# The place of the products with V in TensorE's order: ahead of or behind the first scores of the next quad

## The chip, the cores and the metric

One NeuronCore of one Trainium2 chip runs the whole kernel. The metric is the device time of one execution in microseconds (us); three runs of the kernel before gave 1180.78, 1182.02 and 1182.41. PE is TensorE, DVE VectorE, ACT ScalarE, POOL GpSimd and SP SyncE.

## The reference

The input x is 16 batches of 512 tokens by 128 channels. A modulation gives six vectors for each batch. For each batch

- h = layernorm(x) (1 + ca) + sa
- attention with 16 heads of width 8, as the reshapes of the reference cut them: scores = Q K^T without scale, softmax over 512 keys, times V; plus h, and normalized over the whole batch
- x2 = x + ga * that
- layernorm of x2, scaled and shifted, through a layer of 8 experts of which each token takes its best 2 (hidden width 256, silu gate), and out = x2 + gb * that.

All is float32. The weights of Q, K and V are drawn eight times larger than usual, so that the softmax needs its maximum taken off.

## The kernel before

The kernel has an attention part (to about 820 us) and an expert part. The change is in the attention part alone, which is software pipelined in stages: stage b (0 to 16) makes pass A for batch b and, beside it, pass B for the batch before and the surroundings of the batches b - 3 to b + 2.

**Quads.** A batch has 64 score tiles, 16 heads by 4 column tiles of 128 tokens, each of 128 x 512. They are made four at a time: quad r (0 to 15) with h = 0 to 3. `pass_a` (line 1989) is one product A(r,h) with bf16 parts of Q and K (48 rows), into one of three PSUM banks in turn; DVE's `maximum` (line 1225) reads the bank and leaves the negative maximum of each query (instruction at line 1235). A(m) waits for the maximum of A(m - 3), the last to use its bank. POOL splits the maxima into bf16 parts (`split_max`, twice a stage), PE turns them, and ACT stores them beside Q, as three more rows.

**Pass B.** `pass_b` (line 2002) makes the same scores once more, transposed and with the maximum taken off by those rows (51 rows), into three other banks; ACT's `exps` (line 1767) takes the exponential into `probs`, eight slots, two quads. B(m) waits for the exponential of B(m - 3). Pass B runs LAG = 12 quads behind pass A: in quad r of stage b it works on quad r + 4 of batch b - 1 for r < 12, and on quad r - 12 of batch b from there.

**Halves of the array.** Heads lie in two halves of the partitions: A(r,h) takes half h % 2, B(r,h) the other one. A(r,h) and B(r,h) are issued one behind the other and use different halves of PE's rows.

**Products with V.** `values` (line 2014), called V here, makes eight instructions (four float32 products, each in two steps) that multiply the four tiles of probabilities of a quad with V and a column of ones, into one bank for four quads. It takes all 128 rows, and four groups of columns. It waits for the quad's exponentials, and every fourth time for ACT's copy of the last four quads (`copy_o`, line 1778). ACT's exponentials of quad j wait for the V of quad j - 2, which used the same slots.

**The order on PE** is written out by hand in `stage` (line 2052): for each quad r and each h, A(r,h), then B(r,h), after h = 1 the fills of the shared bank `misc` that `misc_uses` lists for this quad (turning x, the products for q, k, v, turning the maxima and so on), and at the quad's end the V of the quad before in pass B. PE takes its queue in order, so that a wait holds up all behind it.

**The order on DVE** (`stage`, line 1596, with `side`, line 1518) is the four maxima of a quad with other work put between them: sums and normalization of x2 (quads 0, 1, 3), the reciprocal of the denominators (2), statistics of y (7, 8, 9, 11), the choice of experts (7, 9, 10), positions and a score (13, 14), x2 (end of 15). Batch b - 2 and b - 3 are worked on there, so stage 1 has none of it, and stage 2 only a part.

**POOL** issues the scatters of rows to the experts, four indirect DMAs at a time (`scatter`, line 1049), once early and once late in a stage from stage 3 or 4 on. **SP** issues loads and stores.

Of the kernel before, what the change touches and what calls it, by code (L numbers as in the profile page):

```python
# [16 lines left out]
NB, S, D = 16, 512, 128  # L17
# [10 lines left out]
QUADS = 16  # L28
STEPS = 4 * QUADS
LAG = 12  # L30
# [43 lines left out]
def misc_uses(b):  # L74

    uses = [
        (1, "max_rows", b - 1, 1), (5, "h_turn", b - 3, 0), (7, "logits", b - 3, 0), (13, "pos", b - 3, 0), (8, "mean", b - 2, 0),
        (9, "max_rows", b, 0), (11, "var", b - 2, 0), (15, "z_turn", b - 2, 0),
    ]
    uses += [(q, what, b + 2, 0) for q, what in ((2, "x_turn"), (3, "q"), (4, "k"))]  # L80
    uses += [(0, "v", b + 1, 0)]
    if b == 0:
        uses = [u for u in uses if u[2] == 0]
        uses += [(q, what, 2, 0) for q, what in zip((1, 2, 4), FRONT)]
    if b == NB:
        uses = [u for u in uses if u[1] not in ("z_turn", "max_rows") or u[2] == b - 1]
        uses += [(2, "count", 0, 0), (3, "count", 1, 0)]
    return sorted(u for u in uses if 0 <= u[2] < NB)
# [31 lines left out]
def head(group, h):  # L120

    return h % 2, 2 * group + h // 2

def build(nc, x, wqT, wkT, wvT, w1, b1T, w2, b2T, w3, b3, gate_w, cT, wmod, out):
    ctx = ExitStack()
    with ctx:
# [321 lines left out]
        def has(b, first, last):  # L449

            return not isinstance(b, int) or first <= b <= last

        def later(b, n=1):

            return not isinstance(b, int) or b >= n
# [1478 lines left out]
        def _(pe):  # L1934
# [54 lines left out]
            def pass_a(b, r, h):  # L1989
                g, c = r // 4, r % 4  # L1990
                a, n = head(g, h)
                first = HALF * a
                m = b * STEPS + 4 * r + h
                if r + h == 0:
                    pe.wait_ge(s_q_landed[b % 2], (b // 2 + 1) * LOADS * DMA)
                    pe.wait_ge(s_k_landed[b % 2], (b // 2 + 1) * LOADS * DMA)
                if m >= 3:
                    pe.wait_ge(s_max, m - 2)
                pe.matmul(score_a[m % 3][:], Qt[b % BUFS][first:first + ROWS, n, P * c:P * c + P],  # L1999
                          Kt[b % BUFS][first:first + ROWS, n], start=True, stop=True).then_inc(s_a, 1)  # L2000

            def pass_b(b, j, k):
                g, c = j // 4, j % 4
                a, n = head(g, k ^ 1)
                first = HALF * a
                m = b * STEPS + 4 * j + k
                if j % 8 == 0 and k == 0:
                    pe.wait_ge(s_max_moved, (2 * b + j // 8 + 1) * MOVES * DMA)
                if m >= 3:
                    pe.wait_ge(s_exp, m - 2)  # L2010
                pe.matmul(score_b[m % 3][:], Kt[b % BUFS][first:first + ROWS + PARTS, n, P * c:P * c + P],  # L2011
                          Qt[b % BUFS][first:first + ROWS + PARTS, n], start=True, stop=True).then_inc(s_b, 1)

            def values(b, par, j):

                g, c = j // 4, j % 4
                pe.wait_ge(s_exp, b * STEPS + 4 * j + 4)
                if j == 0:
                    pe.wait_ge(s_v_relaid, b + 1)
                if c == 0 and (g or later(b)):  # L2020
                    pe.wait_ge(s_o, 4 * b + g)
                for h in range(4):
                    a, n = head(g, h)
                    ins = pe.matmul(pv_bank[32 * h:32 * h + 2 * DK, :], Vt[:, par, 4 * (N8 * a + n) + c],  # L2024
                                    probs[:, 4 * (j % 2) + h],
                                    start=(c == 0), stop=(c == 3), tile_position=(0, 32 * h))
                ins.then_inc(s_pv, 1)

            def turn(n):
                pe.wait_ge(s_row_in[n % RING], (n // RING + 1) * DMA)  # L2030
                if n:
                    pe.wait_ge(s_ht_rest, n)
                for t in range(BT):
                    ins = pe.transpose(ht_bank[:, P * t:P * t + P], row_in[n % RING][:, t, 0:D], ident[:])
                ins.then_inc(s_ht, 1)

            def up(n, c):
                u = HC * n + c
                if c == 0:
                    pe.wait_ge(s_ht_rest, n + 1)  # L2040
                    pe.wait_ge(s_w12_cur, n + 1)
                if n:
                    pe.wait_ge(s_hid, u - 1)
                w = w12_cur[n % 2]
                for k, to in enumerate((up_gate[c], up_value[c])):
                    at = slice(HID * k + P * c, HID * k + P * c + P)
                    pe.matmul(to[:], w[:, 0, at], ht_first[n % 2][:], start=True, stop=False)  # L2047
                    pe.matmul(to[:], w[:, 0, at], ht_rest[n % 2][:], start=False, stop=False)  # L2048
                    ins = pe.matmul(to[:], w[:, 1, at], ht_first[n % 2][:], start=False, stop=True)  # L2049
                ins.then_inc(s_up, 1)  # L2050

            def stage(b, par):
                for r in range(QUADS):
                    for h in range(4):
                        if has(b, 0, NB - 1):
                            pass_a(b, r, h)
                        if r < LAG and has(b, 1, NB):
                            pass_b(b - 1, r + QUADS - LAG, h)
                        if r >= LAG and has(b, 0, NB - 1):
                            pass_b(b, r - LAG, h)  # L2060
                        if h == 1:
                            for q, what, ub, g in misc_uses(b):
                                if q == r:
                                    fill(what, ub, g)
                    if b == NB and r == LAG - 2:
                        pe.wait_ge(s_max, NB * STEPS)
                        turn(0)
                    if b == NB and r == LAG - 1:
                        turn(1)
                        up(0, 0)  # L2070
                    if r <= LAG and has(b, 1, NB):
                        values(b - 1, 1 - par, r + QUADS - LAG - 1)
                    if r > LAG and has(b, 0, NB - 1):
                        values(b, par, r - LAG - 1)

            pe.wait_ge(s_const, N_CONST)
            fill("x_turn", 0)
# [5 lines left out]
            for f in range(2):  # L2083
                for what in FRONT:
                    if (what, f) != ("x_turn", 0):
                        fill(what, f)
            pe.wait_ge(s_mod_rows, 1)
            over_stages(pe, stage)

# [73 lines left out]
```

## Time and profile before

| | |
|---|---|
| median of three runs | 1182.02 us (1180.78 to 1182.41) |
| the profiled execution, its own time | 1179.09 us |
| its span in the trace, first to last instruction | 1177.2 us |
| granted TensorE clock, mean of the span | 0.956 of full speed |

The profile is of one execution. Its rows give times in us from the span's start. A row of the timeline stands for one or several instructions of one kind (x2, x8); its second number is the time from the start of the first to the end of the last. Rows of DVE and ACT overlap a little: the next instruction starts before the last has ended. The ends of products on PE are modelled, their starts are recorded. An idle time in brackets is that of the engine before the row, with what ended it.

Stages are counted here by the batch of their pass A. The first maximum of stage 1 starts at 87.25 us, that of stage 2 at 131.70, of stage 9 at 474.37 and of stage 10 at 524.23.

### The profile page before, as it was taken

Reading aid. Unit: us, or ns where it says so; the run is one execution under the profiler, and the core shown is the slowest. Engines: PE = TensorE matmul, PEld = TensorE weight load, DVE = VectorE, ACT = ScalarE, POOL = GpSimd, SP = SyncE. Lnnn points to the kernel's source line nnn. Section 1 sums busy time; section 2 is a strip of 40 time slices with the busy share of each in tenths; the row PEclk is TensorE's granted clock in tenths of the full one; section 3 lists DMA queues with packets and bytes.
Section 4 is the critical chain, followed back from the end, with each engine's and each line's share of the span. In section 5 each row is a group of like instructions: output and inputs, shape, how many; then the busy total and the mean of one; then the engine's idle time right before and its main releaser. Section 6 shows DMA issues by size and latency. Waiting matters only on the chain.

```text
span 1177.2 us, 19321 instructions
## 1 busy us (share of the span) xinstructions
PE 979.1 (83%) x5725; PEld 368.6 (31%) x5725; DVE 927.4 (79%) x2045; ACT 792.2 (67%) x1493; POOL 662.7 (56%) x1033
## 2 busy tenths in 40 slices
PE   4699989989988889889898888888888965898780
PEld 2112222222222222222222222212246643566550
DVE  6799899898989989899998999989655744344566
ACT  2138888788777778778787777877765743566540
POOL 3833135566675666756667565363555665656662
PEclk9999999999999999999999999989699987999995
DMA  9889776575566746576565775332333434344446
GB/s 205 150 133 253 153 158 159 125 142 145 105 160 122 142 137 107 162 116 143 135 123 162 102 143 117 102 82 61 93 100 110 154 109 123 100 135 125 144 154 232
DMA packets 369048, 159.61 MB, mean 136 GB/s; under 512 B 290657, under 2 KB 333553, under 8 KB 365233
## 3 DMA queue, kind: packets, MB, share of 16 engines
q1 hardware_dynamic: 347376, 122.06, 47.4%
q10 hardware_dynamic: 12480, 17.57, 4.6%
q0 software_dynamic: 9088, 18.76, 4.6%
q8 instruction: 46, 0.75, 0.3%
q14 instruction: 58, 0.47, 0.2%
HBM read 87.85 MB, written 71.82 MB: 136 GB/s over the span
## 4 chain that ended last, share of the span: by engine, by line
PE 38%; DVE 18%; issue 15%; POOL 14%; ACT 5%; another core or an unknown queue 3%; SPq 3%; DMA 2%; ACTq 1%; POOLq 0%; DVEq 0%
DVE neg_max L1235 15%; PE bank L2024 10%; PE bank L1999 9%; PE bank L2011 4%; POOL rows_dram L1052 3%; PE bank L2115 2%; PE bank L2049 2%; ACT probs L1774 2%; PE bank L1952 2%; PE bank L2047 2%; PE bank L2048 2%; POOL rows L996 1%; PE bank L2124 1%; PE bank L1955 1%
## 5 line engine op out<-in xcount | busy, mean ns | idle before, releaser
L1235 DVE TENSOR_REDUCE neg_max<-bank 128x1 f32<-128x512 f32 x1024 | 643.1, 681 | 68.4 <-PE bank L1999 59.8
L1774 ACT ACTIVATE probs<-bank 128x512 f32<-128x512 f32 x1024 | 545.4, 606 | 134.7 <-PE bank L2011 113.5
L1999 PE MATMUL bank<-Kt,Qt 48*128 48x512 bf16 x1024 | 348.3, 400 | 67.0 <-DVE neg_max L1235 53.9
L2011 PE MATMUL bank<-Qt,Kt 51*128 51x512 bf16 x1024 | 340.4, 395 | 15.4 <-ACT probs L1774 14.8
L2024 PE MATMUL bank<-probs,Vt 128*16 128x512 f32 x2048 | 277.9, 615 | 0.0
L1126 POOL DMA_INDIRECT y_dram<-y_rows,row_in x156 | 152.8, 980 | 101.4 <-DVE y_rows L1667 60.2
L1999 PEld LDWEIGHTS bank<-Kt,Qt 48*128 48x128 bf16 x1024 | 75.8, 94 | 417.8 <-DVE neg_max L1235 362.9
L1052 POOL DMA_INDIRECT rows_dram<-rows,slot x128 | 127.2, 994 | 45.4 <-issue 33.5
L1902 ACT ACTIVATE probs<-bank,w3b_cur 128x512 f32<-128x512 f32 x78 | 53.6, 688 | 85.7 <-remote 40.7
L1660 DVE SCALAR_TENSOR_TENSOR probs<-bank,w3b_cur,probs 128x512 f32<-128x512 f32 x78 | 58.2, 747 | 54.2 <-ACT probs L1902 35.2
L2011 PEld LDWEIGHTS bank<-Qt,Kt 51*128 51x128 bf16 x1024 | 76.6, 94 | 51.8 <-ACT probs L1774 44.0
L2047 PE MATMUL bank<-ht_first,w_cur 128*128 128x512 f32 x156 | 71.0, 455 | 12.6 <-DVE probs L1660 12.5
L1593 DVE TENSOR_TENSOR ht_rest<-bank,ht_first 128x512 fp32r<-128x512 f32 x39 | 27.0, 691 | 60.0 <-ACT ht_first L1874 39.0
L2115 PE MATMUL bank<-probs,w3b_cur 128*128 128x512 f32 x156 | 73.8, 596 | 0.0
L2048 PE MATMUL bank<-ht_rest,w_cur 128*128 128x512 f32 x156 | 64.0, 410 | 0.0
L2049 PE MATMUL bank<-ht_first,w_cur 128*128 128x512 f32 x156 | 63.5, 407 | 0.0
L2024 PEld LDWEIGHTS bank<-probs,Vt 128*16 128x16 f32 x2048 | 33.7, 94 | 70.6 <-issue 61.9
L2124 PE MATMUL bank<-ident,yt 128*128 128x128 f32 x156 | 25.8, 290 | 32.2 <-issue 18.6
L1783 ACT ACTIVATE o_sb<-bank 128x512 f32<-128x512 f32 x64 | 38.6, 603 | 13.3 <-PE bank L2024 12.6
L988 POOL TENSOR_TENSOR f_scaled<-f_norm,mod_all 128x512 f32<-128x512 f32 x14 | 17.7, 1264 | 50.9 <-DVE f_norm L1321 50.9
L1023 POOL TENSOR_TENSOR hits<-pick 128x32 f32<-128x32 f32 x14 | 3.5, 252 | 74.9 <-DVE pick L1388 74.9
L484 POOL CAST max_parts<-neg_max 128x32 bf16<-128x32 f32 x32 | 6.9, 217 | 61.5 <-DVE neg_max L1235 61.5
(236 smaller groups left out, 1244.2 us busy)
## 6 DMA issues: line engine op xcount, KB each, us to landing
o_dram<-o_sb ACTq DMA_DIRECT2D x64, 256.0 KB, 2.6
row_in<-rows_dram SPq DMA_DIRECT2D x39, 260.0 KB
Qt<-q_dram SPq DMA_DIRECT2D x64, 128.0 KB
Kt<-k_dram SPq DMA_DIRECT2D x64, 128.0 KB
y_in<-y_dram SPq DMA_DIRECT2D x16, 512.0 KB
q_dram<-q_parts SPq DMA_DIRECT2D x48, 128.0 KB, 4.8
k_dram<-k_parts SPq DMA_DIRECT2D x48, 128.0 KB, 5.6
rows_dram<-rows SPq DMA_DIRECT2D x4, 1040.0 KB, 5.3
```

The lines of the kernel that those rows point to most:

```text
L1052: pool.indirect_dma_start(rows_dram, bass.IndirectOffsetOnAxis(ap=slot[:, k, t:t + 1], axis=0), rows[:, f % 2, k, t], None).then_inc(s_sca ...
L1126: pool.indirect_dma_start(y2_dram, bass.IndirectOffsetOnAxis(ap=row_in[n % RING][:, t, AT_TOKEN:AT_TOKEN + 1].bitcast(U32), axis=0), y_row ...
L1235: dve.tensor_reduce(neg_max[:, side, a, col:col + 1], score_a[m % 3][:], AX_X, ALU.max, negate=True).then_inc(s_max, 1)
L1660: dve.scalar_tensor_tensor(hidden[n % 2][:, c], up_value[c][:], w3b_cur[n % 3][:, AT_B2 + c:AT_B2 + c + 1], gate_act[c], ALU.add, ALU.mult ...
L1774: act.activation(probs[:, 4 * (j % 2) + (k ^ 1)], score_b[n % 3][:], ACT.Exp).then_inc(s_exp, 1)
L1999: pe.matmul(score_a[m % 3][:], Qt[b % BUFS][first:first + ROWS, n, P * c:P * c + P], Kt[b % BUFS][first:first + ROWS, n], start=True, stop ...
L2011: pe.matmul(score_b[m % 3][:], Kt[b % BUFS][first:first + ROWS + PARTS, n, P * c:P * c + P], Qt[b % BUFS][first:first + ROWS + PARTS, n], ...
L2024: ins = pe.matmul(pv_bank[32 * h:32 * h + 2 * DK, :], Vt[:, par, 4 * (N8 * a + n) + c], probs[:, 4 * (j % 2) + h], start=(c == 0), stop=(c ...
L2047: pe.matmul(to[:], w[:, 0, at], ht_first[n % 2][:], start=True, stop=False)
L2048: pe.matmul(to[:], w[:, 0, at], ht_rest[n % 2][:], start=False, stop=False)
L2049: ins = pe.matmul(to[:], w[:, 1, at], ht_first[n % 2][:], start=False, stop=True)
L2115: ins = pe.matmul(yt_bank[:], w3b_cur[n % 3][:, D * c:D * c + D], hidden[n % 2][:, c], start=(c == 0), stop=(c == HC - 1))
```

## The change

V is called from inside the quad, after h = 0's pass A and ahead of its pass B, and no longer at the end of the quad before. In stage order each V keeps its quad and its neighbours: what stood between B(r-1,3) and A(r,0) now stands between A(r,0) and B(r,0). The function `values_before` works out which batch and quad that is; in quads 0 and 1 of a stage it is one of the stage before in the old count. Nothing else is changed, neither another engine nor a wait, a buffer or a tile.

```diff
--- before.py
+++ after.py
@@ -2049,11 +2049,21 @@
                     ins = pe.matmul(to[:], w[:, 1, at], ht_first[n % 2][:], start=False, stop=True)
                 ins.then_inc(s_up, 1)
 
+            def values_before(b, par, r):
+
+                j = r - LAG - 2
+                if j >= 0 and has(b, 0, NB - 1):
+                    values(b, par, j)
+                if j < 0 and has(b, 1, NB):
+                    values(b - 1, 1 - par, j + QUADS)
+
             def stage(b, par):
                 for r in range(QUADS):
                     for h in range(4):
                         if has(b, 0, NB - 1):
                             pass_a(b, r, h)
+                        if h == 0:
+                            values_before(b, par, r)
                         if r < LAG and has(b, 1, NB):
                             pass_b(b - 1, r + QUADS - LAG, h)
                         if r >= LAG and has(b, 0, NB - 1):
@@ -2068,10 +2078,6 @@
                     if b == NB and r == LAG - 1:
                         turn(1)
                         up(0, 0)
-                    if r <= LAG and has(b, 1, NB):
-                        values(b - 1, 1 - par, r + QUADS - LAG - 1)
-                    if r > LAG and has(b, 0, NB - 1):
-                        values(b, par, r - LAG - 1)
 
             pe.wait_ge(s_const, N_CONST)
             fill("x_turn", 0)
```

## Rows read from the trace of the kernel before

**Rows 1.** The page, busy us of each engine, share of span, instructions.
```profile
PE 979.1 (83%) x5725; PEld 368.6 (31%) x5725; DVE 927.4 (79%) x2045; ACT 792.2 (67%) x1493; POOL 662.7 (56%) x1033
```

**Rows 2.** The page, costliest groups: busy us, mean ns | idle before, releaser.
```profile
L1235 DVE TENSOR_REDUCE neg_max<-bank 128x1 f32<-128x512 f32 x1024 | 643.1, 681 | 68.4 <-PE bank L1999 59.8
...
L2024 PE MATMUL bank<-probs,Vt 128*16 128x512 f32 x2048 | 277.9, 615 | 0.0
```

**Rows 3.** Stretches of stages 1 and 9: us, busy by engine, PEclk, DMA.
```profile
87.25:131.70 44.45, 40.12 (x276) 9.62 (x274) 39.98 (x64) 38.53 (x75) 11.54 (x20) 1.00 0.87 206
...
474.37:524.23 49.86, 44.35 (x301) 12.98 (x300) 45.40 (x98) 38.94 (x77) 31.66 (x57) 1.00 0.65 135
```

**Rows 4.** Waits, 87 to 773 us: us in total, times, longest.
```profile
PEld bank L1999 <- DVE neg_max L1235: 305.0, 449, 2.0
...
DVE neg_max L1235 <- PE bank L1999: 49.6, 72, 2.4
```

**Rows 5.** Timeline, 459.95 to 463.75: start us, us, instructions [idle before <-releaser].
```profile
460.73 0.39 PE L1999 MATMUL bank<-Kt,Qt 48*128 48x512 bf16 x1 [0.21 <-DVE neg_max L1235]
...
461.05 1.05 PE L2024 MATMUL bank<-probs,Vt 128*16 128x512 f32 x8
...
462.03 0.39 PE L1999 MATMUL bank<-Kt,Qt 48*128 48x512 bf16 x1
462.04 0.60 PE L2011 MATMUL bank<-Qt,Kt 51*128 51x512 bf16 x2
...
462.26 0.71 PE L1999 MATMUL bank<-Kt,Qt 48*128 48x512 bf16 x2
...
463.20 0.39 PE L1999 MATMUL bank<-Kt,Qt 48*128 48x512 bf16 x1 [0.23 <-DVE neg_max L1235]
463.21 0.39 PE L2011 MATMUL bank<-Qt,Kt 51*128 51x512 bf16 x1
...
463.52 0.62 PE L2024 MATMUL bank<-probs,Vt 128*16 128x512 f32 x4
```

**Rows 6.** Timeline, narrow cuts at 462.5 (ACT) and 463.12 (DVE).
```profile
462.55 0.60 ACT L1774 ACTIVATE probs<-bank 128x512 f32<-128x512 f32 x1 [0.77 <-PE bank L2011]
...
462.46 1.29 DVE L1235 TENSOR_REDUCE neg_max<-bank 128x1 f32<-128x512 f32 x2
```

**Rows 7.** Lines of DVE, stage 9's stretch: busy us, mean ns.
```profile
L1321 DVE TENSOR_SCALAR f_norm<-x_out,f_mv,f_rstd 128x128 f32<-128x128 f32 x4 | 1.4, 338 | 0.0
...
L1196 DVE BATCH_NORM_AGGREGATE f_mv<-f_stats 128x2 f32<-128x6 f32 x4 | 0.4, 155 | 0.0
...
L1408 DVE COPY pos<-bank 128x32 f32<-128x32 f32 x1 | 0.2, 181 | 0.0
```

**Rows 8.** Timeline, 482 to 488.6, by engine: DVE, PE, POOL.
```profile
481.67 1.88 DVE L1235 TENSOR_REDUCE neg_max<-bank 128x1 f32<-128x512 f32 x3
...
486.12 0.69 DVE L1235 TENSOR_REDUCE neg_max<-bank 128x1 f32<-128x512 f32 x1 [2.32 <-PE bank L1999]
...
486.98 0.68 DVE L1235 TENSOR_REDUCE neg_max<-bank 128x1 f32<-128x512 f32 x1
...
482.54 1.05 PE L2024 MATMUL bank<-probs,Vt 128*16 128x512 f32 x8
483.52 0.39 PE L1999 MATMUL bank<-Kt,Qt 48*128 48x512 bf16 x1
...
483.87 0.96 POOL L1052 DMA_INDIRECT rows_dram<-rows,slot  x1 [0.30 <-issue]
```

**Rows 9.** Before and at a lower clock: timeline, stretch, two fills of k.
```profile
436.06 0.39 PE L2011 MATMUL bank<-Qt,Kt 51*128 51x512 bf16 x1 [1.32 <-ACT probs L1774]
...
438.00:440.00 2.00, 2.00 (x4) 0.50 (x2) 1.07 (x2) 0.96 (x2) 1.92 (x3) 0.50 0.55 143
...
438.11 2.07 PE L1952 MATMUL bank<-hT,wk_sb 128*128 128x512 f32 x2
...
488.89 1.12 PE L1952 MATMUL bank<-hT,wk_sb 128*128 128x512 f32 x2
```

## The prediction

> **What bounds the kernel now.** I read the page first: its engine shares [rows 1] have PE and DVE close together (83% and 79%), and an average over the attention part and the expert part settles nothing, so the costliest groups come next [rows 2]: the maxima of pass A (line 1235) on DVE and the products with V (line 2024) on PE. Third, the stretches of the stages [rows 3]: a steady stage (batch 9, 49.86 us) has DVE busy for 45.40 us, which leaves 4.46 us; stage 1, where DVE has nothing but the 64 maxima, has 4.47 us left of 44.45. DVE is the engine that the attention part runs on, and what PE can give or take lies in that remainder. The waits of 14 stages say the same from both ends [rows 4]: before a pass-A product PE waited 305.0 us in 449 places for a maximum to free a bank, and DVE waited 49.6 us in 72 places for a pass-A product, 3.5 us a stage.
>
> Last, one plain quad in order of time [rows 5]. A(11,3) starts at 460.73 behind a maximum, V at 461.05 (0.32 later), A(12,0) at 462.03 (0.98 later) with B(12,0) only 0.01 behind it, the next A at 462.26 (0.23 later); the maximum of A(12,0) starts at 462.46 [rows 6], 0.43 behind its product, and A(12,3), which waits for that maximum's bank, stands at 463.20, 0.74 later. So the quad is a closed loop: 0.32 + 0.98 + 0.43 + 0.74 = 2.47 us. ACT closes a second one: B(12,0) 462.04, its exponential 462.55 to 463.15 [rows 6], B(12,3) 463.21, V 463.52 [rows 5]; with 0.98 from V to the next B that is 2.46. DVE alone would take four maxima, two of which are 1.29 less one of 0.68 apart [rows 2, 6], 0.61 x 4 = 2.44 us. Three bounds within 0.03 us: a quad without other work for DVE has nothing to spare. Two more facts: A and B use different halves of the array's rows, and start in pairs; and the pair, not the single product, takes the 0.23.
>
> **The change, part by part.** No instruction is added or dropped: Of the 2,048 V products [rows 2], 256 groups of eight, 242 pass behind one A each; the last 14 lie in stage 16, which has no pass A, and keep their place. V issues no DMA; SP and POOL are not moved past. POOL's relay of V waits for a whole batch of V, a stage ahead of its use, and costs nothing. ACT's copies of o (four a stage) follow V and slide with it; what hides that is the exponential's own wait for B(r,0), which stands behind V before and after.
>
> Part one: **a pair is split.** A(r,0) goes first and alone, then V, then B(r,0), alone too, because A(r,1) uses the same half of the rows as B(r,0). Where both took one place of 0.23 they now take two. Also a wait is put ahead of V: A(r,0) needs the bank of A(r-1,1), and behind it in PE's queue now stand V, B(r,0) and so ACT's next exponential. The new loop by the same rows: A(r,0) to V 0.32, V to B(r,0) 0.98, to A(r,1) 0.23, to the start of its maximum 0.43, to A(r+1,0) 0.74: 2.70 us, against 2.47. ACT's loop: B to exponential 0.51, exponential and B(r,3) 0.66, to A(r+1,0) 0.23, to V 0.32, to B 0.98: 2.70 as well. So +0.23 in each quad that the loop sets. The trace has no A alone ahead of V, so bounds: nothing, if the lone products lie beside V or in PE's waits; 0.32, if the whole step from a product to V comes on top. I take 0.23, the step of the rows that are the same products. How V and the halves go together: V's row lasts 1.05 and A starts 0.98 behind it, against 0.23 behind a pair, so PE started nothing of A beside the better part of V [rows 5]. The Trainium skill, page TensorEngine Tiling (Array Packing), section Key Properties, says that a change of the tiling mode drains the engine; by that the lone A cannot lie beside V and the price is the full 0.23, and without it the price would sink towards 0; the 0.98 agrees with it.
>
> Which quads: those where DVE's four maxima (2.44) and its other work stay under 2.70. By the code's places and the durations of stage 9 [rows 7] quads 4, 5, 6, 11, 12, 13 and 14 have none or one small operation (the copy of pos, 0.2 us); quad 3 has four normalizations (1.4), and quad 1, the least loaded of the others, 0.4 us of sums. Seven quads x 0.23 = 1.61 us a stage. The fills of k, pos and h_turn lie in quads 4, 13 and 5 and lengthen PE's own row there, by the same 0.23 for the split pair.
>
> Part two: **a score ahead.** Twice a stage, about POOL's four scatters, PE's results come late as a whole: V starts at 482.54 and A(3,0) at 483.52, yet the maximum starts at 486.12, after 2.32 us idle [rows 8], while POOL's scatters run to 483.87 + 0.96. With A(3,0) ahead of V (its bank is free then) DVE would do that maximum and the normalization behind it inside the idle time: 486.98 - 486.12 = 0.86 us gained [rows 8]. Bounds: 0, if A's result is held back like V's; 0.86. I take 0.86, since the maxima of the last products ahead of V ran on without a gap, three in 1.88 us. At the other stall, at the stage's end, I take 0: one score more is worth little where the next, behind V, is held until the scatters are over, and there the DVE that comes later merely waits less.
>
> The sum. Stages 4 to 14: 11 x (1.61 - 0.86) = 8.3. Stages 3 and 15: 1.61 + 0.75 = 2.4. Stage 2, with no second-norm and routing work yet: some 12 quads x 0.23 = 2.8. Stage 1, none at all: 16 x 0.23 = 3.7. Stage 0, where V stands in quads 14 and 15 only: 0.5. Together +17.7 us, about 1.5%. What is late next is all behind it: the expert part starts from the last stage, and nothing there is touched. The profiled execution took 1179.09 us, so 1196.8 in its terms; the median of the runs shown is 2.9 above it, 1182.02, and in its terms the forecast is **1199.7 us**.
>
> **Rivals.**
> *Faster: the pair's price is hidden.* PE waits 305.0 us for maxima [rows 4], and one could place the lone products there; then only the gain of 0.86 in 11 stages is left: 1182.0 - 9.5 = 1172.5. For it speaks that total, and that DVE's idle time is where V stands ahead of A(r,0). Against it: the loop of 2.47 already contains that wait, and the new one is longer. The point that decides is A(r,1): it must be read within 2.44 us of A(r-1,1), and by the rows it takes 2.70.
> *No change.* Quads 4 to 6 follow the stall and can use its backlog; a further 0.61 at the stage's end, and stages 1 to 3 as they are half hidden: four quads cost 4 x 0.23 x 11 = 10.1, half of the other stages' 9.4 is 4.7, and 0.86 and 0.61 in 11 stages give back 16.2: -1.4 us, 1180.6. It asks that both stalls give back a whole maximum.
> *Slower still: the clock.* With V behind a wait PE has longer holes. At 438 to 440 the granted clock was 0.50, that is 1.2 GHz, behind a wait of PE of 1.32; the fill of k took 2.07 us there and 1.12 at 2.4 GHz [rows 9], 0.95 more. One more such drop in each of 14 stages: +13.3 on the forecast, 1213. The Trainium skill, TensorE: Matmul & The Clock Gate, Part 1, has the half rate as the default and activity as what lifts it; by that the rule could bite here, and by the rows most stages are at 1.00 in spite of as many waits [rows 3].
>
> **How the numbers follow.** Forecast 0.66, faster rival 0.12, no change 0.12, clock 0.10. With the forecast's own bounds: no gain at the stalls, +17.7 + 9.5 = 27.2, 1209; quads 4 to 6 free, 3 x 0.23 x 11 = 7.6 less, 1192; a price of 0.32 a quad instead of 0.23 adds 10. To hold 8 in 10 the range must reach down to the case of no change and up past 1209: 1180 to 1212; it leaves out the faster case, most of the clock's and a little of the forecast. A measurement here tells some 0.2% (2.4 us) from nothing. Faster 0.12; same 0.12; slower 0.76.
>
> **What would show it.** Right: in quads 11, 12 and 14 the time from V to V goes from 2.47 to about 2.70; each V starts about 0.32 behind an A that has no B beside it, and B(r,0) 0.98 behind V; DVE's idle time moves from ahead of the first maximum of a quad to ahead of the second; stage 1 is about 3.7 us longer, stage 9 about 0.75. Wrong: plain quads that stay at 2.47 (then the split pair is hidden), idle time of DVE under 49.6 us in the same 14 stages, or a fast stage 1.

## The result, and the profile after

The changed kernel takes 1200.27 us (median of nine runs, 1194.23 to 1205.55), the kernel before 1182.44 in the same comparison (ten runs): ratio 1.0148, interval 1.0127 to 1.0169. The forecast was 1199.7 in 1180 to 1212. The profiled execution of the changed kernel took 1193.79 us, its span is 1191.9; 14.7 more than before. It is the fastest of the runs of the change, so the two traces hold 14.7 of the 17.8 us that lie between the medians. Medians of the experiments take in slow runs too, while ratios and intervals are of the fast ones, those within 1.5% of the fastest of their kernel.

The page of the changed kernel first: busy us, share of the span and instructions of each engine, the chain that ended last, and the groups that answer to [rows 1, 2] (busy us, mean ns | idle before, releaser).

```profile
PE 1034.8 (87%) x5725; PEld 388.7 (33%) x5725; DVE 934.9 (78%) x2045; ACT 790.4 (66%) x1493; POOL 664.0 (56%) x1033
...
PE 62%; issue 10%; DVE 9%; ACT 8%; another core or an unknown queue 4%; SPq 3%; DMA 2%; ACTq 1%; POOL 1%; DVEq 0%
...
L1235 DVE TENSOR_REDUCE neg_max<-bank 128x1 f32<-128x512 f32 x1024 | 650.8, 681 | 79.5 <-PE bank L1999 65.9
...
L2024 PE MATMUL bank<-probs,Vt 128*16 128x512 f32 x2048 | 276.0, 612 | 0.0
```

The same 5,725 products keep PE busy for 55.7 us longer: what two products share counts once, so fewer lie beside one another. DVE's idle time ahead of the maxima rose from 68.4 [rows 2] to 79.5.

The stretches of stages 1 and 9, as in [rows 3], and of all the stages from 1 on (us, busy by engine from PE to POOL, granted clock, DMA). The stages are cut at their second maximum and not at the first, which the change moves:

```profile
87.93:134.95 47.02, 44.44 (x275) 11.29 (x276) 40.22 (x65) 38.61 (x76) 11.55 (x21) 1.00 0.80 185
485.60:535.96 50.36, 47.20 (x297) 14.03 (x298) 45.52 (x99) 38.84 (x77) 31.51 (x57) 1.00 0.66 135
...
87.93:790.00 702.07, 662.02 (x4133) 191.30 (x4137) 631.69 (x1319) 547.00 (x1078) 391.22 (x707) 1.00 0.62 135
...
748.00:752.00 4.00, 3.68 (x15) 0.68 (x15) 2.81 (x7) 1.78 (x5) 2.46 (x2) 0.57 0.59 165
```

Stage 1 went from 44.45 us to 47.02, with DVE's work as it was; stage 9 from 49.91 (by the same cut) to 50.36. The granted clock is 1.00 in the mean of these stretches. Within them it fell once, to 0.57 from 748 to 752; in the trace of before it fell four times in the same stages (0.72 from 436 to 442, 0.57 from 526 to 530, 0.66 from 635 to 640 and from 737 to 742).

The waits of the stages, 87 to 790 us, as in [rows 4], and one more wait of before (87 to 773 us, the same stages):

```profile
PEld bank L2011 <- ACT probs L1774: 222.2, 312, 1.6
...
PEld bank L1999 <- DVE neg_max L1235: 74.4, 222, 1.6
...
DVE neg_max L1235 <- PE bank L1999: 55.1, 112, 1.7
```

```profile
PEld bank L2011 <- ACT probs L1774: 23.8, 50, 1.6
```

PE's waits for DVE fell from 305.0 to 74.4: V now stands in that time and PE comes to the maxima later. Most of this wait did not go but changed its partner, as the waits of pass B for ACT's exponentials rose from 23.8 to 222.2. DVE's waits for PE rose from 49.6 to 55.1 and from 72 places to 112.

One plain quad, 12, in the timeline of PE, then two cuts of DVE's at 521.4 and 522.8, to hold against [rows 5, 6]:

```profile
520.90 0.39 PE L1999 MATMUL bank<-Kt,Qt 48*128 48x512 bf16 x1
521.22 1.05 PE L2024 MATMUL bank<-probs,Vt 128*16 128x512 f32 x8
522.20 0.39 PE L2011 MATMUL bank<-Qt,Kt 51*128 51x512 bf16 x2
522.43 0.38 PE L1999 MATMUL bank<-Kt,Qt 48*128 48x512 bf16 x2
...
523.59 0.39 PE L1999 MATMUL bank<-Kt,Qt 48*128 48x512 bf16 x1
523.91 0.62 PE L2024 MATMUL bank<-probs,Vt 128*16 128x512 f32 x4
...
521.43 3.90 DVE L1235 TENSOR_REDUCE neg_max<-bank 128x1 f32<-128x512 f32 x6
...
522.85 0.69 DVE L1235 TENSOR_REDUCE neg_max<-bank 128x1 f32<-128x512 f32 x1
```

A(12,0) at 520.90, V 0.32 later, B(12,0) 0.98 behind V, A(12,1) 0.23 behind that, its maximum 0.42 later, A(13,0) 0.74 behind the maximum: 2.69 from V to V, where [rows 5] had 2.47. Each link is the one that was forecast. One thing is not: B(12,0) isn't alone, B(12,1) stands beside it, and A(12,1) and A(12,2) follow as a pair.

The early scatters of stage 9 and the fill of k behind them (DVE, PE, POOL), to hold against [rows 8, 9]:

```profile
493.74 0.68 DVE L1235 TENSOR_REDUCE neg_max<-bank 128x1 f32<-128x512 f32 x1
494.34 0.39 DVE L1321 TENSOR_SCALAR f_norm<-x_out,f_mv,f_rstd 128x128 f32<-128x128 f32 x1
496.06 0.69 DVE L1235 TENSOR_REDUCE neg_max<-bank 128x1 f32<-128x512 f32 x1 [1.33 <-PE bank L1999]
...
500.28 1.29 DVE L1235 TENSOR_REDUCE neg_max<-bank 128x1 f32<-128x512 f32 x2 [0.62 <-PE bank L1999]
...
493.85 0.38 PE L1999 MATMUL bank<-Kt,Qt 48*128 48x512 bf16 x1
...
498.80 1.13 PE L1952 MATMUL bank<-hT,wk_sb 128*128 128x512 f32 x2
499.86 0.39 PE L1999 MATMUL bank<-Kt,Qt 48*128 48x512 bf16 x1
...
493.75 0.96 POOL L1052 DMA_INDIRECT rows_dram<-rows,slot  x1 [0.30 <-issue]
```

One maximum more (493.74) is done inside the stall, and DVE idles 1.33 there instead of 2.32. But at the fill of k it now idles 0.62, waiting for A(4,2) at 499.86; before it came to that place late and ran through.

Where the time of a stage went can be summed by rounds: round r runs from the start of the maximum of A(r,1) to that of A(r+1,1), so that a V at the new place in quad r + 1, and the pair that it splits, lie in round r. These are the medians over stages 5 to 13 of each kernel's trace, worked out from the starts on DVE; the kernels after the first two are those of the experiments below. Rounds 0, 1, 3, 6, 9 and 10 are left out: they lie within 0.10 us of before, but for round 1 of before_late and quad_3_late (3.08 and 3.02, before 2.84) and round 3 of plain_quads (4.18, before 2.91). The sum is over all 16:

```
round             2     4     5     7     8    11    12    13    14    15    sum
before          5.30  2.62  2.65  2.89  3.08  2.48  2.48  2.71  2.52  4.95  49.65
after           4.60  3.25  2.86  3.10  2.79  2.68  2.69  2.87  2.66  4.89  50.33
quad_3          4.51  3.12  2.65  2.89  2.79  2.48  2.48  2.71  2.52  4.93  49.12
busy_quads      4.59  3.12  2.65  3.10  2.79  2.48  2.48  2.71  2.66  4.82  49.44
before_swapped  5.29  2.84  2.69  2.89  2.83  2.69  2.69  2.78  2.61  4.65  49.94
change_swapped  4.59  2.96  2.86  3.11  2.79  2.50  2.51  3.05  2.48  4.99  49.78
pair_kept       4.64  3.17  3.00  2.99  2.83  2.55  2.57  3.07  2.65  4.71  50.18
pair_kept_3     4.59  2.82  3.00  2.89  2.79  2.55  2.48  3.07  2.64  4.60  49.39
plain_quads     5.09  4.94  2.86  2.89  2.79  2.68  2.69  2.87  2.80  5.37  54.19
plain_and_3     4.45  3.25  2.86  2.89  2.79  2.68  2.69  2.87  2.80  5.26  50.48
before_again    4.53  2.62  2.65  2.89  3.05  2.48  2.48  2.71  2.51  4.82  48.65
before_late     5.29  3.25  2.71  2.89  2.87  2.51  2.48  2.76  2.47  4.09  49.52
swapped_late    4.58  3.11  2.86  2.89  2.83  2.49  2.51  2.84  2.51  4.70  49.26
quad_3_late     4.40  3.33  2.71  2.89  2.78  2.51  2.48  2.76  2.46  3.59  48.16
```

So by the medians a steady stage of the change loses 0.14 to 0.21 in each of the rounds 5, 7, 11, 12, 13 and 14 and 0.63 at the fill of k, and gets back 0.70 at the early scatters and 0.29 in round 8. A median leaves out the stages that are unlike the others, and before has several, with a short stall or a lower clock: by the mean of stages 4 to 14 round 2 gives 0.24 (4.82 to 4.58) and round 4 takes 0.17 (3.03 to 3.20). As wholes these 11 stages differ by 7.2 us, 0.65 each.

### The profile page after: what moved, and what is told of

Same layout as the page of the kernel before. It is cut to its first block, busy times and chain, and to the rows that moved or that the text cites. A ratio compares the mean times of both kernels' runs of the same rounds, so it can differ in the third digit from the quotient of the medians.

```text
span 1191.9 us, 19321 instructions
## 1 busy us (share of the span) xinstructions
PE 1034.8 (87%) x5725; PEld 388.7 (33%) x5725; DVE 934.9 (78%) x2045; ACT 790.4 (66%) x1493; POOL 664.0 (56%) x1033
## 4 chain that ended last, share of the span: by engine, by line
PE 62%; issue 10%; DVE 9%; ACT 8%; another core or an unknown queue 4%; SPq 3%; DMA 2%; ACTq 1%; POOL 1%; DVEq 0%
PE bank L2024 19%; PE bank L1999 14%; PE bank L2011 12%; DVE neg_max L1235 6%; ACT probs L1774 5%; PE bank L1952 3%; PE bank L2121 2%; PE bank L2049 2%; PE bank L2047 1%; DMA y_in<-y_dram 1%; PE bank L2048 1%; PE bank L1977 1%; PE bank L2130 1%; PE bank L1955 1%
## 5 line engine op out<-in xcount | busy, mean ns | idle before, releaser
L1235 DVE TENSOR_REDUCE neg_max<-bank 128x1 f32<-128x512 f32 x1024 | 650.8, 681 | 79.5 <-PE bank L1999 65.9
L1999 PE MATMUL bank<-Kt,Qt 48*128 48x512 bf16 x1024 | 336.2, 395 | 18.0 <-DVE neg_max L1235 8.2
L2011 PE MATMUL bank<-Qt,Kt 51*128 51x512 bf16 x1024 | 288.7, 393 | 32.5 <-ACT probs L1774 26.1
L2011 PEld LDWEIGHTS bank<-Qt,Kt 51*128 51x128 bf16 x1024 | 70.9, 93 | 322.8 <-ACT probs L1774 258.3
L1999 PEld LDWEIGHTS bank<-Kt,Qt 48*128 48x128 bf16 x1024 | 81.7, 94 | 140.9 <-DVE neg_max L1235 108.7
L988 POOL TENSOR_TENSOR f_scaled<-f_norm,mod_all 128x512 f32<-128x512 f32 x14 | 17.8, 1269 | 46.3 <-DVE f_norm L1321 46.3
```

Source lines behind the costliest of these rows:

```text
L1235: dve.tensor_reduce(neg_max[:, side, a, col:col + 1], score_a[m % 3][:], AX_X, ALU.max, negate=True).then_inc(s_max, 1)
```

## Experiments

Three groups of four kernels; those of one group ran on one chip. The kernel before had medians of 1180.97 us in the first, 1164.05 in the second and 1168.65 in the third, so ratios are taken inside a group. The rounds 3 to 14 are compared across groups, as they differ by at most 0.03 between the two traces of before; those of the stalls can't be (round 2 is 5.30 in one of these traces and 4.53 in the other). Theory: what costs is the split pair, in the quads where the loop through PE has nothing to spare; the early stall gives some back. Rivals: V's new wait itself (V behind A(r,0)), the fills, the clock.

### First group: where in the stage the new place costs

**quad_3, busy_quads, plain_quads.** V stands behind A(r,0) in some quads only, in the others at the end of the quad before:

```diff
-                        if h == 0:
+                        if h == 0 and r in NEW:
                             values_before(b, par, r)
...
+                    if (r + 1) % QUADS not in NEW:
+                        if r + 1 < QUADS:
+                            values_before(b, par, r + 1)
+                        else:
+                            values_before(b + 1, 1 - par, 0)
```

NEW is (3,) in quad_3, (0, 1, 2, 3, 7, 8, 9, 10, 15) in busy_quads, (4, 5, 6, 11, 12, 13, 14) in plain_quads.

> V at the new place only in quad 3, where the early scatters hold PE's results back. Theory: DVE does one maximum and one normalization more inside the wait, its idle time before the first maximum of quad 3 goes from 2.3 us to some 1.4 ahead of the second, 0.86 us in 11 stages: about 1173 us (1170 to 1179). Rival, the gain is given back in quad 4, whose fill of k makes PE late there: 1180 to 1184 us.

Measured: 1175.36 us, ratio 0.9954 (0.9924 to 0.9984), in the expected range and faster than both kernels. Its rows, of DVE and PE at the stall and the fill of k of stage 9:

```profile
482.47 0.69 DVE L1235 TENSOR_REDUCE neg_max<-bank 128x1 f32<-128x512 f32 x1 [1.54 <-PE bank L1999]
...
484.18 1.98 DVE L1235 TENSOR_REDUCE neg_max<-bank 128x1 f32<-128x512 f32 x3
486.46 0.69 DVE L1235 TENSOR_REDUCE neg_max<-bank 128x1 f32<-128x512 f32 x1 [0.31 <-PE bank L1999]
...
484.98 1.12 PE L1952 MATMUL bank<-hT,wk_sb 128*128 128x512 f32 x2
```

Round 2 falls from 5.30 to 4.51, but round 4 grows from 2.62 to 3.12, with its pairs whole. The fill of k takes 1.12 in either kernel. In before, DVE was still at work on the maximum of A(3,3) when the fill began, and the fill lay beside work that was late; here DVE has caught up and waits. So 0.5 of the 0.8 that the stall gives is asked back one quad later, and the rival held in part. Round 8 gives 0.29 on top, and a stage is 0.53 shorter by the medians: times 10 stages 5.3, against 5.6 measured (as wholes, stages 4 to 14 of the two traces differ by 8.1). Stage 11 of before (round 2 4.45, round 4 3.12, round 8 2.78) and stage 5 of before_again, a second trace of it (4.23, 3.12 and 2.78), show the same without any change of order, so the debt is not tied to the place of V. Not every short stall brings it: stage 11 of before_again has 4.29, 2.68 and 3.01.

> V at the new place only in the quads in which DVE has other work (0 to 3, 7 to 10, 15), at the old place in the others. Theory of the split pair: nothing is paid where DVE's own work is over 2.70 us, stages 1 and 2 pay some 3.3 us, and the early scatters give 0.86 us in 11 stages: about 1176 us (1171 to 1183). Rival, each quad pays alike: 9/16 of +17.8, 1192 us.

Measured: 1179.75, ratio 1.0006 (0.9968 to 1.0043), in the expected range but without the gain that was expected. The plain quads are at 2.48, round 2 at 4.59, round 4 at 3.12; round 7 pays 0.21 and round 14 0.14, for the V in quads 8 and 15, and with stage 1 (46.3 us against 44.5) that uses the gain up.

> V at the new place only in quads 4, 5, 6 and 11 to 14, at the old place in the others. Theory of the split pair: seven quads x 0.23 in 15 stages, and no score ahead at the scatters: +24 us, about 1206 us (1199 to 1211), more than the whole change. Rival, each quad pays alike: 7/16 of +17.8, 1190 us.

Measured: 1227.01, ratio 1.0377 (1.0316 to 1.0437), far above what was expected. The plain quads came out as expected, 2.68 and 2.69. The rest goes with the clock: all its runs have a mean granted clock of 0.921 to 0.931 over the span, those of before beside them 0.942 to 0.959. The trace is of the slowest of its runs, 1238.44. The stages as a whole and three stretches of 2 us in stage 9 (us, busy by engine, clock, DMA), then PE's row of the fill of k in them:

```profile
86.00:815.00 729.00, 658.82 (x4104) 182.89 (x4096) 623.95 (x1308) 544.16 (x1070) 386.64 (x700) 0.94 0.58 130
...
516.00:518.00 2.00, 0.69 (x4) 0.12 (x2) 1.47 (x4) 0.67 (x2) 0.05 (x1) 1.00 1.04 291
518.00:520.00 2.00, 2.00 (x12) 0.39 (x13) 2.00 (x6) 1.88 (x4) 0.73 (x1) 0.76 0.73 168
520.00:522.00 2.00, 2.00 (x5) 0.53 (x5) 1.07 (x2) 1.09 (x2) 1.92 (x3) 0.50 0.44 135
...
520.87 1.89 PE L1952 MATMUL bank<-hT,wk_sb 128*128 128x512 f32 x2
```

**pair_kept.** V behind A(r,0) and B(r,0), so that the pair is whole, and V still behind the wait of A(r,0).

```diff
                         if h == 0:
-                            values_before(b, par, r)
...
                         if r >= LAG and has(b, 0, NB - 1):
                             pass_b(b, r - LAG, h)
+                        if h == 0:
+                            values_before(b, par, r)
```

> V stands behind the whole first pair, A(r,0) and B(r,0), in every quad, and still behind the wait for a bank of pass A. Theory of the split pair: the loop is 0.32 + 0.98 + 0.43 + 0.74 = 2.47 us again, from V to V in quads 11 and 12, the score ahead at the early scatters stays (0.86 us in 11 stages), so about 1173 us (1168 to 1180). Rival, the wait ahead of V is the cost: V to V about 2.70 and about 1200 us, as with the change.

Measured: 1195.23, ratio 1.0162 (1.0107 to 1.0218): missed. The quads 11 and 12 went back only to 2.55 and 2.57. PE and ACT in quad 12 of stage 9:

```profile
520.66 0.37 PE L2011 MATMUL bank<-Qt,Kt 51*128 51x512 bf16 x1
520.97 1.05 PE L2024 MATMUL bank<-probs,Vt 128*16 128x512 f32 x8
521.95 0.39 PE L1999 MATMUL bank<-Kt,Qt 48*128 48x512 bf16 x1
...
523.54 0.62 PE L2024 MATMUL bank<-probs,Vt 128*16 128x512 f32 x4
...
522.09 1.57 ACT L1774 ACTIVATE probs<-bank 128x512 f32<-128x512 f32 x3 [0.80 <-PE bank L2024]
```

The exponential of B(12,0) waits for V, whose slots it takes over: it starts 1.12 behind V's start, and 1.45 from there to the next V makes 2.57. In before B(12,0) itself comes behind V, and that wait is over when the product is ready. The repair of one loop closed another.

### Second group: the split pair and the wait, each alone

**before_swapped, change_swapped.** Pass B takes the heads of a quad in the order of pass A, so that B(r,k) uses the half of A(r,k). In the order of before that splits the pairs of a quad, with V where it was; in the changed order it makes B(r,0) and A(r,1), which then stand behind V, a pair. The edit, in `pass_b` and `exps` of either kernel:

```diff
-                a, n = head(g, k ^ 1)
+                a, n = head(g, k)
...
-                    act.activation(probs[:, 4 * (j % 2) + (k ^ 1)], score_b[n % 3][:], ACT.Exp).then_inc(s_exp, 1)
+                    act.activation(probs[:, 4 * (j % 2) + k], score_b[n % 3][:], ACT.Exp).then_inc(s_exp, 1)
```

> The kernel before, V at its old place, with the same swap of halves in pass B: now B(r,3) stands alone ahead of V and A(r,0) alone behind it. No wait is moved. Theory of the split pair: 2.70 us from V to V in quads 11 and 12, no score ahead, about +24 us: 1205 us (1197 to 1212). Rival: 2.47 and 1182 us.

> The change as it is, but pass B takes its four tiles in the other order of halves, so that B(r,h) uses the same half as A(r,h): A(r,0) can then run beside B(r-1,3), and B(r,0) beside A(r,1). The wait ahead of V stays. Theory of the split pair: both loops are 2.47 us again, V to V in quads 11 and 12; with the score ahead at the early scatters about 1173 us (1168 to 1182). Rival, the wait ahead of V or what V holds up is the cost: 2.70 and about 1200 us.

Measured: before_swapped 1180.68, ratio 1.0155 (1.0109 to 1.0202); change_swapped 1179.55, ratio 1.013 (1.0073 to 1.0187). PE in quad 12 of before_swapped (stage 9):

```profile
516.86 1.05 PE L2024 MATMUL bank<-probs,Vt 128*16 128x512 f32 x8
517.84 0.39 PE L1999 MATMUL bank<-Kt,Qt 48*128 48x512 bf16 x2
518.07 0.38 PE L2011 MATMUL bank<-Qt,Kt 51*128 51x512 bf16 x2
...
519.01 0.39 PE L1999 MATMUL bank<-Kt,Qt 48*128 48x512 bf16 x1
519.24 0.38 PE L2011 MATMUL bank<-Qt,Kt 51*128 51x512 bf16 x1
519.55 0.62 PE L2024 MATMUL bank<-probs,Vt 128*16 128x512 f32 x4
```

B(12,3) starts 0.23 behind A(12,3) and no longer beside it, and behind V A(12,0) and A(12,1) start together. With V in its old place and no new wait ahead of it, the split pair alone makes the plain quad 2.69 (519.55 - 516.86). With V in the new place and the pair whole it is 2.50 and 2.51. So in rounds 11 and 12 it is the pair, and not the wait: here the theory held from both sides, and round 14 agrees (2.61 and 2.48, before 2.52). In rounds 5, 7 and 13, which hold fills, it did not: the split pair alone has them at 2.69, 2.89 and 2.78, next to before, and with the pair whole they stay at 2.86, 3.11 and 3.05.

Of the totals, before_swapped came out in its range (1205, 1197 to 1212, on a before of 1182), change_swapped did not: it was expected near 1173 and lost 1.3%. Its rounds 4, 5, 7 and 13 are 0.21 to 0.34 over those of before. The rounds account for neither total: their sums are 0.29 and 0.13 over before's, some 3 and 1.5 us in 11 stages, where the ratios make 18 and 15 us. No trace of before was taken on the chip of this group, so where the rest lies stays open. Quad 13 of change_swapped, stage 9 (PE, then DVE):

```profile
517.00 1.05 PE L2024 MATMUL bank<-probs,Vt 128*16 128x512 f32 x8
517.99 0.39 PE L2011 MATMUL bank<-Qt,Kt 51*128 51x512 bf16 x1
517.99 0.39 PE L1999 MATMUL bank<-Kt,Qt 48*128 48x512 bf16 x1
...
518.52 0.41 PE L1981 MATMUL bank<-hits,before 128*128 128x32 f32 x2
...
519.09 0.39 PE L1999 MATMUL bank<-Kt,Qt 48*128 48x512 bf16 x2
...
519.51 0.69 DVE L1235 TENSOR_REDUCE neg_max<-bank 128x1 f32<-128x512 f32 x1 [0.38 <-PE bank L1999]
```

Between V and the fill (L1981) only one new score is made, A(13,1), as A(13,0) is already done ahead of V; DVE runs out and waits 0.38 for A(13,2) at 519.09. That became the next theory.

**pair_kept_3.** pair_kept with 12 slots of `probs` (three quads), so that the exponential waits for the V of quad j - 3; y shares the tile of `attn` to make room, so POOL's wait for z moves ahead of its writes to that tile. The number of the slot follows in the exponential and in V (not shown).

```diff
-        probs = sb("probs", [P, 8, S])
+        probs = sb("probs", [P, 12, S])
...
-        y = sb("y", [P, S])
+        y = attn
...
-                    act.wait_ge(s_pv, b * QUADS + j - 1)
+                    act.wait_ge(s_pv, b * QUADS + j - 2)
```

> V behind the pair A(r,0), B(r,0), as in the run before, but with twelve slots of probabilities instead of eight, so that the exponential of B(r,0) waits for a V one quad earlier (y shares attn's tile to make room). Theory: in that run the quad's loop was V, ACT's wait for it, two exponentials and B(r+1,0), 1.12 + 0.49 + 0.66 + 0.31 = 2.58 us; without that wait 2.47, about 1175 us (1168 to 1183). Rival, the wait of A(r,0) ahead of V sets it: 2.57 and 1195 us.

Measured: 1187.55, ratio 1.0178 (1.0129 to 1.0227). Quad 12 is at 2.48, so ACT's wait for V was what set it in pair_kept; quad 11 stays at 2.55, and the rounds 5 and 13, which hold fills, at 3.00 and 3.07. The total was missed, and its rounds do not show where: they sum to 49.39, below before's 49.65. Stages 1, 2 and 4 of its trace take 1.9, 2.5 and 2.8 us more than those of before. What the shared tile has in that was not tried.

**plain_and_3.** NEW is (3, 4, 5, 6, 11, 12, 13, 14): quad 3 closes the stall at which plain_quads lost its clock.

> V at the new place in quads 3, 4, 5, 6 and 11 to 14. The run with the plain quads alone cost 46 us where 24 were expected, and its granted clock fell, mostly in quad 3, where V at the old place was held back at the early scatters. Theory: with a score ahead in quad 3 the clock falls as seldom as with the change, and the sum is +24 - 9: 1197 us (1190 to 1204), mean granted clock 0.95 or more. Rival, the new place in the plain quads lowers the clock by itself: 1215 us or more, clock 0.93.

Measured: 1195.21, ratio 1.0266 (1.0228 to 1.0303), more than expected. At quad 3 the clock no longer falls; in four stages (3, 6, 8 and 11) it does in rounds 10 and 11, which take 3.26 to 3.75 and 4.64 to 4.71, against 2.79 and 2.68 in most others, some 11 us together. The clock's mean from 87 to 790 us is 0.98, and over the span its runs have 0.942 to 0.948, where 0.95 or more was expected and before has 0.954 to 0.962 beside them: the rival held in part. Its rounds 4, 5, 11 and 12 are otherwise those of the change.

### Third group: the place of the fills

**before_again** is the kernel before. **before_late, swapped_late and quad_3_late** are before, change_swapped and quad_3 with each fill behind the third products of its quad:

```diff
-                        if h == 1:
+                        if h == 2:
                             for q, what, ub, g in misc_uses(b):
```

> The kernel before, unchanged, for its rounds on this chip, so that the others of this group can be set against it round by round. In all theories the quads come out as in the first profile of it: plain quads 11 and 12 at 2.48, quad 4 at 2.62, the round from quad 2 to 3 at 5.3 us in most stages of 4 to 13; where the chip's time is another than 1182, the difference lies in the expert part or at half clock, not in these rounds.

> The order of before, with every fill of the spare bank behind the third products of its quad (A(r,2), B(r,2)) and not behind the second. Theory: in before two scores lie ahead of a fill already and DVE is busy for longer than the fill (two maxima 1.23 us, fill some 1.1), so a third gains next to nothing: quads 4, 7 and 13 within 0.1 us of before, ratio 0.995 to 1.005. Rival: a fill costs its own length on PE wherever it stands and a later one pushes V and the next quad: ratio over 1.005.

> The change with pass B's halves swapped (the pairs are whole, plain quads 2.50) and the fills behind the third products. Theory: what is left of the loss there is that only one new score lies ahead of a fill; with two ahead, quads 4, 5, 7 and 13 come back from 2.96, 2.86, 3.11, 3.05 to some 2.62, 2.65, 2.89, 2.71, together 1.1 us a stage, 12 us over 11 stages and some 2 in the others: ratio about 1.000 (0.994 to 1.006) where it was 1.013, less what the early stall gives (0.7 a stage, in it already). Rival: the fills cost there because PE itself has no room, wherever they stand: quads unchanged, ratio 1.010 to 1.016.

> V behind A(r,0) in quad 3 alone, fills behind the third products. Theory: quad 4, which went from 2.62 to 3.12 when quad 3 gave DVE's idle time away, comes back to some 2.65, since the fill of k then has one more score ahead of it: 0.45 us in 10 to 12 stages, 5 us, so ratio about 0.991 where quad 3 alone had 0.9954 (0.987 to 0.996). Rival: the 0.5 is a debt of PE's, not of the fill's place: quad 4 stays at 3.1, ratio 0.995 or more.

Measured: before_again 1174.98 (one run); before_late 1177.32, ratio 1.0052 (1.0011 to 1.0093); swapped_late 1177.81, ratio 1.0033 (0.9992 to 1.0073); quad_3_late 1169.83, ratio 0.997 (0.9933 to 1.0006).

- before_again has the plain quads and round 4 as expected, but round 2 is not at 5.3 in most stages: of stages 4 to 13 five are at 4.23 to 4.53, five at 5.06 to 5.29. In the first profile of before only three of the ten lie below 5.1, in the changed kernel all are at 4.34 to 4.84. What the change gains at the stall, before has by itself in some stages.
- before_late went to the rival: round 4 from 2.62 to 3.25. In before the fill of k (488.89, [rows 9]) lies in the time in which A(4,2) has to wait for the maximum of A(3,3) anyway; behind the third products it comes after that wait.
- swapped_late fell from 1.013 to 1.0033, in the range of the theory, which yet held in part only: round 7 is back at 2.89 and round 13 falls from 3.05 to 2.84, with 0.17 of DVE's idle time left in it in stage 9; round 5 stays at 2.86, and round 4 rises to 3.11. Of the 1.11 us a stage by which these four rounds of change_swapped stood over before, 0.28 came back; the late stall, round 15, is a further 0.29 shorter (4.99 to 4.70), though this round differs by 0.13 between the two traces of before. The sum of the rounds fell by 0.52 a stage, some 5 us over ten, and the ratio by twice that, which the two intervals leave room for.
- quad_3_late stayed with the rival: round 4 is 3.33, not 2.65. The fill's place does not pay back what quad 3 took; quad_3 itself remains the version to keep.

## Why the prediction came out

The sign and the loop of the plain quads were right, and the total is 0.6 us from the forecast. That it came so near is luck: two terms were off by as much in opposite directions, and before lost time to four drops of the clock where the change had one, which no term held.

1. **The pair, 0.23 in seven quads, 1.61 a stage.** Rounds 11 and 12 pay 0.20 and 0.21, rounds 5, 7, 13 and 14 pay 0.21, 0.21, 0.16 and 0.14, and with 0.13 in round 4 (3.25 less quad_3's 3.12) that makes 1.26 a stage. The split pair of quad r + 1 lies in round r: quads 4 and 11, which the prediction had among the seven, paid nothing (rounds 3 and 10), and quads 8 and 15, which it had not, paid (busy_quads shows these two alone). That it is the pair, before_swapped and change_swapped show in rounds 11, 12 and 14, 0.55 of the 1.26, and in stage 1, where change_swapped takes 45.02, between the 44.45 of before and the 47.02 of the change. In rounds 4, 5, 7 and 13, which hold fills, the price is there with the pair whole too; it comes with the new place, and swapped_late has it go in round 7 and mostly in 13 when the fill stands later, but not in 4 and 5. That B(r,0) would stand alone was wrong: it starts beside B(r,1). The price is the same in a plain quad, since A(r,1) comes 0.23 behind B(r,0) either way.
2. **The stall gives 0.86.** The mechanism was there, one maximum in the idle time. Round 2 gave 0.70, round 4 took 0.50 back (quad_3 shows this without the pair's price), and round 8 gave 0.29, which also comes with quad 3 alone: 0.49 in all. With the 1.26 that is 0.77 a stage, and the sums of the rounds differ by 0.68; by the means, round 2 gave less still. This is the step that was mis-sized. It took the end of the stall for a gain and didn't ask what lay hidden in the lateness that it removed: the fill of k, at 488.89 beside a DVE that was behind.
3. **The stages.** Forecast and measured, from the same cuts of the two traces: stage 0 0.5 and 0.5; stage 1 3.7 and 2.6; stage 2 2.8 and 1.8; stages 3 and 15 2.4 and 4.4; stages 4 to 14 8.3 and 7.2. Together 17.7 and 16.4, and the expert part behind them came out a little shorter than in the trace of before. In stage 1 eleven of 16 rounds pay 0.14 to 0.23 and round 0 pays 0.28, but the rounds 2, 4 and 10 nothing: its fills had room.
4. **V in the shadow of a lone A.** TensorEngine Tiling (Array Packing) of the Trainium skill, section Key Properties, has a change of mode drain the engine, and by it the full price was forecast. V starts 0.32 behind A(12,0), and B(12,0) 0.98 behind V, as before: by the starts no product of the other kind lies beside the better part of V, and the trace agrees. How far they overlap at its two ends the rows don't tell, as ends are modelled.
5. **The rivals.** Faster: PE's waits for DVE fell from 305.0 to 74.4 us, but A(12,1) still comes 0.23 too late, which was the point that decided. No change: it asked that the stage's end give back a whole maximum, and round 15 gave 0.06; rounds 4 and 5 were not free either. The clock: the change had fewer drops than before (1.00 from 88 to 790 us, before 0.99), and the rival is out for it. For two partial versions it came true: plain_quads came out 22 us over its own forecast, more than the 13.3 that had been put on it, and plain_and_3 lost some 11 in the rounds where its clock fell.

What stays open: PE has idle stretches of about a microsecond at the scatters in before too ([rows 9] show one drop), and why plain_quads has so many more drops was not separated. The pair, the fills and the stall do not add up over the versions (the split alone 1.6%, the new place without the split 1.3%, both 1.5%). That each shows only where the others leave a quad without room is a guess; how much of the 1.5% is the pair is thus not shown, only that the plain quads and stage 1 pay for it.

## What to carry to other kernels

Where two products share the array, cost a reordering in pairs: find which partner each product loses and gets, and how many starts a round then has. A stall that one edit shortens hides work of the next step; add that work's own time before booking the gain. And move a step only in the place that gains: V behind A(r,0) in quad 3 alone took 0.5% off, while in all quads it cost 1.5%.

## What was not expected of the hardware

- By their recorded starts, PE's products do not always start in the order of the queue: B(12,1) at 522.20 stands 0.23 ahead of A(12,1), which comes before it in the program and uses the half of the rows that B(12,0) has. TensorE: Matmul & The Clock Gate, Part 3, The mechanism, in the Trainium skill, has products start and end strictly in order; by the starts in these rows a product of the free half goes first, and the measurement decides.
- Around POOL's four indirect DMAs, twice a stage, PE's results are seen late: A(3,1) starts at 493.85 and its maximum at 496.06, 1.35 behind the end of the last scatter (493.75 + 0.96), while in a plain quad a maximum starts 0.42 to 0.43 behind its product. ACT's next exponential starts at 496.09 too, so it is not DVE alone that is held. What holds them is not shown. The versions move which result is held, and the stall stays.
